# A language-model layer on one core: token gathers and their round trip one row tile earlier, quantised transposes behind the output projection

### What is the reference?

```python
def _L0_tok_ref(input_ids, unigram_table, ngram_table, W, b, norm_w):
    feats = [unigram_table[input_ids]]
    ...
        feats.append(ngram_table[_hash_ngram(windows)])
    concat = jnp.concatenate(feats, axis=-1)
    out = concat @ W + b
    var = jnp.mean(out * out, axis=-1, keepdims=True)
    return out * jax.lax.rsqrt(var + EPS) * norm_w
...
    # attention, in chunks: (q k^T * decay, causal) v + (q * exp(cum)) S, with a state S carried on
    o = o * jax.lax.rsqrt(jnp.mean(o * o, axis=-1, keepdims=True) + EPS) * norm_w
    return o @ Wo
...
    # feed-forward: rows rounded to -127..127, weights to -1, 0, 1
    x_q = ste_quantize(x, beta, -127.0, 127.0)
    y = jnp.einsum('bsi,oi->bso', x_q, w_q)
    return y * alpha * beta
...
    h = _L0_tok_ref(x, ...)
    h = h + _L0_attn_ref(_layernorm(h, axis=-1), ...)
    h = h + _L0_ffn_ref(_layernorm(h, axis=-1), L0_ffn_weight)
```

### Which lines change?

In step t the kernel now shuffles tile n + 2 and gathers tile n + 3; the gather and the shuffle of one more tile (6 and 5) are put ahead of the loop. The transposes of the quantised rows (`yq_transpose`) go behind the output projection on TensorE, and the copy of their result (`xqT_copy`) goes behind three splits and the decay's exponentials on ScalarE.

```diff
@@ SyncE, a_phase
-                    if more or nxt and t < TM - 1:
-                        cat_shuffle(b, n + 1)
+                    if more or nxt and t < 2:
+                        cat_shuffle(b, n + 2)
@@ SyncE, ahead of the loop
             cat_shuffle(0, TM)
+            cat_shuffle(0, TM + 1)
             q_phase(0, 0, False)
@@ GpSimd, a_phase
-                    if more or nxt and t < 2:
-                        gather(b, c + 6, 0, 1)
+                    if more or nxt and t < 1:
+                        gather(b, c + 7, 0, 1)
                     if t >= 1:
                         layer2(b, c - 1)
-                    if more or nxt and t < 2:
-                        gather(b, c + 6, 1, NG)
+                    if more or nxt and t < 1:
+                        gather(b, c + 7, 1, NG)
@@ GpSimd, ahead of the loop
+            gather(0, TM + 2)
             q_phase(0, 0, False)
@@ TensorE, a_phase
                     on_transpose(b, c - 1)
-                    if t >= 2:
-                        yq_transpose(b, c - 2)
                     if nxt:
...
                     out_proj(b, c - 1, mmb)
+                    if t >= 2:
+                        yq_transpose(b, c - 2)
                     attend(b, c, nxt)
@@ ScalarE, a_phase
                         cat_split(b, n, 1 if t >= 1 else 2)
-                    if t >= 2:
-                        xqT_copy(b, c - 2)
                     act.wait_ge(p32_ok, tiles(b, c))
...
                         cat_split(b, n + 1, 0)
+                    if t >= 2:
+                        xqT_copy(b, c - 2)
                     act.wait_ge(att_mm, tiles(b, c))
```

### What did one profiled run look like?

How to read it: one execution, slowest core, us unless ns; L and a number is a source line. 1 busy time by engine, 2 the same in 40 slices (tenths; PEclk the granted TensorE clock), 3 DMA queues, 4 the chain that set the end, 5 groups by cost and what they waited for, 6 DMA issues and landing times.

```text
span 2043.8 us, 30112 instructions
## 1 busy us (share of the span) xinstructions
PE 1638.8 (80%) x10087; PEld 872.5 (43%) x10149; DVE 1274.5 (62%) x2170; ACT 887.3 (43%) x1870; POOL 706.4 (35%) x1026
## 2 busy tenths in 40 slices
PE   6868879787796878878788796877969789696885
PEld 3434444443443444444344444434434344343442
DVE  5557566575765757566575765657656476565754
ACT  3334444344443444434444443444444445343453
POOL 3135141441514425053341524315243251432422
PEclk9888979889898989989889898898989889798897
DMA  6234142432315233142342324323143331424110
GB/s 237 63 99 116 61 110 65 120 103 81 111 43 147 80 103 105 56 118 74 103 119 62 110 62 119 103 91 102 44 139 86 105 104 57 114 78 104 57 32 21
DMA packets 145233, 189.39 MB, mean 93 GB/s; under 512 B 11904, under 2 KB 104384, under 8 KB 145088
## 3 DMA queue, kind: packets, MB, share of 16 engines
q1 hardware_dynamic: 129672, 137.04, 23.7%
q0 software_dynamic: 15360, 50.34, 8.6%
q10 hardware_dynamic: 56, 0.00, 0.0%
HBM read 123.25 MB, written 64.09 MB: 92 GB/s over the span
## 4 chain that ended last, share of the span: by engine, by line
DVE 31%; PE 26%; ACT 16%; issue 12%; DMA 12%; SPq 2%; POOL 1%; DVEq 0%; ACTq 0%; POOLq 0%
DVE catB L1052 6%; DMA catq<-cat_scr 5%; DMA cat_scr<-cat 4%; DVE xn L1154 3%; DVE catT L1057 3%; DVE bst L1067 3%; ACT dec L914 3%; PE mmc L261 2%; PE mmc L262 2%; PE mmc L263 2%; DVE hbuf L1074 2%; ACT xn L883 2%; PE mma L261 2%; PE sco L261 2%; PE mma L262 2%
## 5 line engine op out<-in xcount | busy, mean ns | idle before, releaser
L1052 DVE STREAM_TRANSPOSE catB<-catq 128x512 f32<-128x512 f32 x180 | 196.4, 1091 | 160.4 <-DMA catq<-cat_scr 160.3
L457 POOL TENSOR_SCALAR_AFFINE_SELECT dec<-dec 128x512 f32<-128x512 f32 x64 | 40.9, 639 | 517.5 <-ACT dec L914 516.9
L865 ACT ACTIVATE catT<-catB 128x512 f16<-128x512 f32 x180 | 111.7, 621 | 234.7 <-DVE catB L1052 234.7
L1057 DVE SCALAR_TENSOR_TENSOR catT<-catB,catT 128x512 f16<-128x512 f32 x180 | 146.3, 813 | 100.7 <-ACT catT L865 100.7
L261 PE MATMUL sco<-qT,kT 128*128 128x128 f16 x248 | 51.5, 238 | 146.2 <-DVE o L1294 82.7
L261 PE MATMUL mma<-wt,catT 128*128 128x512 f16 x384 | 161.6, 421 | 5.9 <-ACT th L900 2.9
L261 PE MATMUL mmc<-wt,catT 128*128 128x512 f16 x384 | 163.5, 426 | 2.1 <-DVE catT L1048 2.1
L262 PE MATMUL mmc<-wt,catT 128*128 128x512 f16 x384 | 161.6, 421 | 0.0
L262 PE MATMUL mma<-wt,catT 128*128 128x512 f16 x384 | 160.7, 418 | 0.0
L263 PE MATMUL mmc<-wt,catT 128*128 128x512 f16 x384 | 159.7, 416 | 0.0
L263 PE MATMUL mma<-wt,catT 128*128 128x512 f16 x384 | 158.3, 412 | 0.0
(11 more groups left out here) (325 smaller groups left out, 4995.4 us busy)
## 6 DMA issues: line engine op xcount, KB each, us to landing
cat_scr<-cat SPq DMA_DIRECT2D x60, 768.0 KB, 3.3
catq<-cat_scr SPq DMA_DIRECT2D x240, 192.0 KB, 4.1
cumb<-cum_scr SPq DMA_DIRECT2D x64, 256.0 KB, 3.8
out_dram<-obuf SPq DMA_DIRECT2D x64, 256.0 KB, 2.0
k32T<-in_L_tok_W_dram SPq DMA_DIRECT2D x8, 256.0 KB, 6.6
cat<-n_L_tok_ngram_table_dram,idx_now POOLq DMA_INDIRECT x128, 3.6
cat<-L_tok_unigram_table_dram,idx_now POOLq DMA_INDIRECT x64, 4.1
vs<-in_L_tok_W_dram SPq DMA_DIRECT2D x4, 256.0 KB, 8.1
```

The source lines that it names most:

```text
L865: copy(catT[:, g, 0, :], catB_slot(c, g), ACT.Copy, scale=SW).then_inc(cat_hi[g], 1)
L1052: V.transpose(catB_slot(c, g).rearrange("p (q m i) -> p m q i", q=KD, m=4), catq[:, c % 2, :, g, :].rearrange("p m (j q) -> p m q j", q=KD ...
L1057: V.scalar_tensor_tensor(catT[:, g, 1, :], catB_slot(c, g), SW, catT[:, g, 0, :], ALU.mult, ALU.subtract).then_inc(cat_lo[g], 1)
```

### What were the times without the change?

| | us |
|---|---|
| median of 3 runs (lowest, highest) | 2041.6 (2038.52, 2047.63) |
| the profiled execution, its time / its span | 2045.55 / 2043.8 |
| TensorE matmuls busy | 1638.8 (80%) |
| VectorE busy | 1274.5 (62%) |
| ScalarE busy | 887.3 (43%) |
| GpSimd busy | 706.4 (35%) |
| mean granted TensorE clock | 0.914 of full speed |
| chain that ended last | VectorE 31%, TensorE 26%, ScalarE 16%, issue 12%, DMA 12% |

### Did it help?

The kernel now needs 7.1% less time.

| | before | after |
|---|---|---|
| median of 4 runs, us (lowest, highest) | 2043.96 (2038.52, 2047.63) | 1898.03 (1897.14, 1898.57) |
| span of the profiled execution, us | 2043.8 | 1896.7 |
| mean granted TensorE clock | 0.914 | 0.958 |
| TensorE matmuls busy, us | 1638.8 | 1598.1 |

The kernel after is faster: ratio 0.9288, 95% interval 0.9264 to 0.9311, 146 us by the medians.

What follows compares the result with a forecast made beforehand. It took TensorE's waiting in the attention phase, chiefly behind VectorE's read-back stall, as the bound. From 2041.6 us it subtracted 162 (stall and clock) and 49, giving 1831, said as 1835 us, range 1760 to 1920.

Steps and rivals of the forecast that it cites:

- The stall of 139.6 us: Between first and second attention row tile: TensorE's waits for attention sums behind VectorE's read-back stall vanish, 139.6 us.
- 22 us more from the clock behind the stall: Behind the stall, granted clock averages 0.93 over 21 us; recovering it saves 1.5 us each time, 22 us in all.
- 49 us from the third tile and the quantised rows: Attention phase, less certain gains: a third counted of 147 us from third-tile idle, quantised-row waits and half clock.
- 3 us in one window: Third tile: gather-write-read chain leaves TensorE 3.0 us idle of 10.4, 45 us over 15.
- 60 of 118.9 us of waits for quantised rows: TensorE's quantised-row waits: the move touches two of four transposes per macro tile, about 60 us.
- the half clock behind one such wait: After one quantised-row wait, 5.6 us run at clock 0.50; could save 2.8 us, 42 us over 15.
- VectorE's fixed order puts other waits in place of these: Attention phase: reason for counting only a third, 49 us, of the 147 us of less certain gains.
- That nothing else would hold VectorE: At the former stall: only two transposes of 1.09 us and two splits remain, nothing holding VectorE so long.
- Slower by collisions: Earlier read-back collides with decay-sum spread; later transposes hold feed-forward matmuls about 1 us, 32 places: 2070 us; slower 0.03.

### Why was the prediction right in the cause and too large in the size?

The main cause: once per macro tile VectorE stood still for a read-back from device memory, and everything behind it in its order, the attention sums that TensorE waits for above all, stood still too. The read-back was late because its write stood in SyncE's order behind a transfer of decay sums that waits for ScalarE's exponentials: with only the order of these two swapped, the kernel before took 1961.8 us, 84 us less. The change took VectorE's waits for the read-back from 160.3 us to nothing, and the kernel fell from 2044.0 to 1898.0 us, 146 us. With the gathers, the write and the read-back moved alone it took 1897.0 us; with the later transposes alone 2044.0 us (the kernel before on the same chip: 2045.5 us).

**The stall of 139.6 us is gone: right.** The forecast said that TensorE's waits for the attention sums would vanish whole. They did, and the stretch between the first and the second attention tile fell by 144.2 us over 15 macro tiles (331.8 to 187.6 us), nearly all that the profiled execution gained.

**22 us more from the clock behind the stall: wrong.** The forecast added the half-clock time after the stall to the stall itself. The stretch with the stall gave back only 4.6 us beyond the 139.6, and the stretch behind it, from the second to the third tile, 0.7 us, though its granted clock rose from 0.89 to 0.93. With the transposes of the quantised rows later and all else as before, the clock of that stretch rose to 0.97 and its time stayed at 328.4 us. TensorE has slack there: 147 added matmuls in the second to fourth tiles, 47.5 us by their own records, moved the time from 1898.0 to 1902.4 us, and what they cost came in the 16th and last macro tile, beside which no further tokens are made. So a matmul at the lower clock cost next to nothing there, as the engine waited afterwards anyway. The Trainium skill ("Perfetto Trace Analysis", section "Optimization Strategies") advises, when TensorE is idle waiting for others, to work on the engines that block the critical path; the runs here agree, since the gain came from ending VectorE's stall, and none from the 118.9 us that TensorE waited for quantised rows.

**49 us from the third tile and the quantised rows: wrong, it was about nothing.** The forecast read TensorE's idle time (3 us in one window, put down to the gather, write and read-back; 60 of 118.9 us of waits for quantised rows) and the half clock behind one such wait as time on the path, and counted a third. The 3 us were the wait for the quantised rows too, so it stood twice in the sum:

```profile
1031.02 0.60 PE L600 MATMUL trb<-ident,yq 128*128 128x128 bf16 x4 [3.65 <-ACT yq L885]
```

Next to none of it came: the stretches between the second, third and fourth tiles changed by 0.7 and 0.5 us. TensorE's wait for the quantised rows fell by 108.4 us, to 10.5 us and not by about 60, but its wait for the parts of the attention output rose from 12.4 to 100.9 us (two banks), and that for the normalised rows from 16.0 to 60.4 us. The results that it needs next come from the same chain through VectorE and ScalarE, which did not get shorter.

**VectorE's fixed order puts other waits in place of these: right as a direction.** It took not two thirds of that part but nearly all of it. An added VectorE operation of 0.68 us in the second to fourth tile cost 16.7 us for 30.8 us of work, where TensorE's extra work cost almost none; so VectorE is on the path of part of these stretches. From the second to the third tile it cost only 1.8 us, since a later VectorE operation that had ended 0.3 us behind one of GpSimd's still did so, and became 0.5 us shorter. The 21.9 us of that stretch, the same in both kernels, are a chain through VectorE and ScalarE with about 1.1 us of this wait for GpSimd in it, and in the kernel after no TensorE piece stands in it.

**That nothing else would hold VectorE: right for the whole change, and only for it.** With one of four round trips moved and the gathers left, the first stretch fell nearly as far (189.7 us), but the next grew from 328.4 to 396.7 us, and the kernel took 1968.0 us. There the next tile's gather landed late, and its round trip, for which VectorE had not waited before, held it 67.7 us. In the whole change, with the gathers and all round trips a tile forward, this wait is not there; which of the two keeps it away was not run apart.

**Slower by collisions: did not come.** ScalarE's exponentials waited 10.1 us in all for the spread of the decay sums in the kernel after, against 9.1 us before, and VectorE 0.1 us ahead of its transposes. The later transposes alone cost nothing that shows: 2044.0 us, a ratio of 0.9996 (0.9985 to 1.0006).

The terms add up to 211 us against 146 measured: the stall term held, and the terms added to it (22 and 49 us) came to almost nothing. The stall term alone would have given 2041.6 - 139.6 = 1902 us; the measured time lies within the forecast range because that range reaches 1920 us and so holds this case too, not because the sum was right.

### What carries over to other kernels?

The wait that the whole chain shared was worth its length here (139.6 us of TensorE's waits, 144.2 us won); 118.9 us of waits of the same engine, where it had slack, were worth nothing. So ask of each wait whether the next one just takes its place. Before prefetching deeper, read what the issuing queue was doing when the transfer could have gone: two swapped lines on SyncE gave 84 of 146 us here. And move a round trip with everything ahead of it: here, with a stall of one tile taken away and its gathers left, 68 us of waiting came back at the next tile.

### What did the runs show of the hardware?

The granted clock is no measure of the time won. With the transposes of the quantised rows put back TensorE ran at a mean clock of 0.943 and was busy 1614.9 us; in the kernel after it was 0.958 and 1598.1 us. The times were 1897.0 and 1898.0 us, ratios of 0.9272 (0.9256 to 0.9287) and 0.9288 (0.9264 to 0.9311) to the kernel before.

A VectorE operation can last as long as GpSimd's beside it. The same subtraction of 128x512 f32 took 0.54 us in the last of the 15 stretches from the second to the third attention tile and 1.67 to 1.69 us in the 14 others, where it began while GpSimd worked on two operations of 1.16 us and ended 0.3 us behind the second.
